# Three global maxima of a quantised feed-forward: crossing the partitions by a TensorE transpose instead of a GpSimd all-reduce

**Profiler page.** One profiled execution on the slowest core, in us unless ns is written; L12 is line 12 of the kernel. 1 busy time (PEld: TensorE's weight loads), 2 busy tenths in 40 slices (PEclk: granted clock), 3 DMA queues, 4 the chain that ended last, 5 costly groups with the idle time before them and its releaser, 6 DMA issues. The chain is left out here.

```text
span 2874.8 us, 46379 instructions
## 1 busy us (share of the span) xinstructions
PE 2587.7 (90%) x16294; PEld 2389.6 (83%) x16294; DVE 1722.6 (60%) x2703; ACT 1326.7 (46%) x2294; POOL 516.4 (18%) x771
## 2 busy tenths in 40 slices
PE   4859999698999999999999999999999696999069
PEld 2548888587999999999999999999999675989057
DVE  7756665434666666666666666666666374258742
ACT  3321111224555565555555555555555344368632
POOL 3211011000111111111112111111111173001600
PEclk8979999899999999999999999999999798999589
DMA  5251222335222223222233222222221161021411
GB/s 133 77 186 57 79 91 71 102 120 166 72 82 74 77 81 100 74 75 82 74 95 90 71 82 73 75 77 83 72 80 53 32 191 45 29 73 69 160 37 52
DMA packets 174621, 245.34 MB, mean 85 GB/s; under 512 B 10795, under 2 KB 139819, under 8 KB 174484
## 3 DMA queue, kind: packets, MB, share of 16 engines
q1 hardware_dynamic: 173332, 236.21, 27.7%
q10 hardware_dynamic: 1152, 7.34, 0.6%
HBM read 197.37 MB, written 46.14 MB: 85 GB/s over the span
## 5 line engine op out<-in xcount | busy, mean ns | idle before, releaser
L120 PE MATMUL psum<-p_wh,p_ch 128*125 128x256 f32 x1536 | 443.0, 288 | 0.9 <-DVE p_kt L1274 0.9
L121 PE MATMUL psum<-p_wl,p_ch 128*125 128x256 f32 x1536 | 431.9, 281 | 0.0
L122 PE MATMUL psum<-p_wh,p_cl 128*125 128x256 f32 x1536 | 431.9, 281 | 0.0
L120 PE MATMUL psum<-p_ch,p_wh 128*128 128x374 f32 (+1 forms) x1024 | 344.4, 336 | 11.4 <-DVE p_cl L1265 11.4
L122 PE MATMUL psum<-p_ch,p_wl 128*128 128x374 f32 (+1 forms) x1024 | 344.0, 336 | 0.0
L1221 ACT ACTIVATE p_p<-psum,p_negm 112x751 f32<-112x751 f32 x256 | 224.9, 884 | 256.5 <-DVE p_negm L1293 256.5
L121 PE MATMUL psum<-p_cl,p_wh 128*128 128x374 f32 (+1 forms) x1024 | 342.7, 335 | 0.0
L1274 DVE TENSOR_TENSOR p_kt<-psum,p_kt 64x376 fp32r<-64x376 f32 (+1 forms) x256 | 140.0, 547 | 261.3 <-ACT p_kt L1204 259.5
L1164 POOL TENSOR_TENSOR p_hold<-p_rinv 112x1 f32<-112x1 f32 x256 | 49.4, 193 | 1343.9 <-DVE p_rinv L1300 1343.8
L120 PEld LDWEIGHTS psum<-p_wh,p_ch 128*125 128x125 f32 x1536 | 285.6, 186 | 1.1 <-DVE p_kt L1274 1.1
L121 PEld LDWEIGHTS psum<-p_wl,p_ch 128*125 128x125 f32 x1536 | 286.1, 186 | 0.0
(11 more groups left out here) (254 smaller groups left out, 5930.0 us busy)
## 6 DMA issues: line engine op xcount, KB each, us to landing
kv_land<-in_ctx_t SPq DMA_DIRECT2D x256, 376.0 KB, 3.3
p_q<-scratch_qT SPq DMA_DIRECT2D x64, 224.0 KB, 3.7
p_wq<-in_w_q SPq DMA_DIRECT2D x24, 384.0 KB, 3.6
scratch_wdq<-p_wt SPq DMA_DIRECT2D x24, 384.0 KB, 2.6
p_xt<-scratch_x SPq DMA_DIRECT2D x10, 896.0 KB, 6.1
kv_wland<-in_wkv SPq DMA_DIRECT2D x8, 1024.0 KB, 10.7
p_ctxn<-in_ctx SPq DMA_DIRECT2D x8, 896.0 KB, 7.9
scratch_x<-p_xt SPq DMA_DIRECT2D x8, 896.0 KB, 4.8
```

The lines of the kernel that those rows point to most:

```text
L120: nc.tensor.matmul(out, a_hi, b_hi, start=first, stop=False)
L121: nc.tensor.matmul(out, a_hi, b_lo, start=False, stop=False)
L122: return nc.tensor.matmul(out, a_lo, b_hi, start=False, stop=last)
```

**Old kernel.**

| what | value |
|---|---|
| median of 3 executions | 2879.86 us (2879.69 to 2883.64) |
| profiled execution, its own time | 2876.84 us |
| profiled execution, span of the trace | 2874.8 us |
| TensorE busy, share of the span | 90% |
| VectorE, ScalarE, GpSimd busy | 60%, 46%, 18% |
| mean granted TensorE clock | 0.949 of full speed |

**Reference program.**

```python
def act_qdq(x):
    qmax = 2.0 ** (ACT_BITS - 1) - 1.0            # 32767
    scale = jnp.maximum(jnp.max(jnp.abs(x)) / qmax, 1e-12)
    return jnp.clip(jnp.round(x / scale), -qmax - 1.0, qmax) * scale
...
x = act_qdq(x)                                    # maximum "y"
up = act_qdq(x @ lpbq_dequant(w_up).T)            # maximum "um"
gate = act_qdq(x @ lpbq_dequant(w_gate).T)        # maximum "g"
sig = fixed_qdq_u16(jax.nn.sigmoid(gate))
gate = act_qdq(gate * sig)                        # maximum "gm"
o = act_qdq(gate * up)                            # maximum "om"
return o @ lpbq_dequant(w_down).T
```

**Change tried.** A new helper, `spread_scale`, takes the place of `overall_scale` for `y`, `gm`, `um` and `om`; `g` keeps the GpSimd all-reduce. (`gm` and `um` stand next to each other, at one place of the kernel.) The column of partition maxima is read 128 times over by a TensorE transpose against the identity, so that all 128 maxima stand in every partition of a PSUM bank; VectorE then reduces along the row. The steps behind that are as before.

```diff
+def spread_scale(nc, m, name, ident, spread, maxima, scale, inverse, factor=None):
+    top, all_top = m.sb(f"{name}_top", [P, 1]), m.sb(f"{name}_all", [P, 1])
+    steps, spread_ready = m.sem(f"{name}_steps"), m.sem(f"{name}_spread")
+
+    def on_tensor(pe):
+        pe.wait_ge(steps, 1)
+        nc.tensor.transpose(spread, top[:, :].broadcast_to([P, P]), ident[:, :]).then_inc(spread_ready, 1)
+
+    def on_vector(dve):
+        v = nc.vector
+        v.tensor_reduce(top[:, :], maxima, AX.X, ALU.max).then_inc(steps, 1)
+        dve.wait_ge(spread_ready, 1)
+        v.tensor_reduce(all_top[:, :], spread, AX.X, ALU.max).then_inc(steps, 1)
+        n = 2
+        dve.wait_ge(steps, n)
...
-        y_pool, y_vector, y_steps = overall_scale(nc, m, "y", ymax[:, :], sy[:, :], iy[:, :])
+        y_tensor, y_vector, y_steps = spread_scale(nc, m, "y", ident, psum[:, 7, 0:P], ymax[:, :], sy[:, :], iy[:, :])
         g_pool, g_vector, g_steps = overall_scale(nc, m, "g", gmax[:, :], sg[:, :], ig[:, :])
...
             def _(pool):
-                y_pool(pool)
                 g_pool(pool)
...
-                act.wait_ge(y_steps, 3)
+                act.wait_ge(y_steps, 4)
...
             def _(pe):
+                y_tensor(pe)
                 with pe.Fori(0, NE // 2) as i:
...
-        u_pool, u_vector, _ = overall_scale(nc, m, "um", umax[:, :], su[:, :], iu[:, :])
-        g_pool, g_vector, _ = overall_scale(nc, m, "gm", g2max[:, :], s2[:, :], i2[:, :])
-        o_pool, o_vector, o_steps = overall_scale(nc, m, "om", omax[:, :], so[:, :], io[:, :], su2[:, :])
+        u_tensor, u_vector, _ = spread_scale(nc, m, "um", ident, psum[:, 6, 0:P], umax[:, :], su[:, :], iu[:, :])
+        g_tensor, g_vector, _ = spread_scale(nc, m, "gm", ident, psum[:, 7, 0:P], g2max[:, :], s2[:, :], i2[:, :])
+        o_tensor, o_vector, o_steps = spread_scale(nc, m, "om", ident, psum[:, 5, 0:P], omax[:, :], so[:, :], io[:, :], su2[:, :])
...
             def _(pool):
-                g_pool(pool)
-                u_pool(pool)
                 for j in range(NI1):
...
-                o_pool(pool)
...
-                act.wait_ge(o_steps, 5)
+                act.wait_ge(o_steps, 6)
...
             def _(pe):
+                g_tensor(pe)
+                u_tensor(pe)
+                o_tensor(pe)
                 pe.wait_ge(w_lo, WS)
```

More of the change, by code:

```diff
@@ L1675, in overall_scale, with phase_project @@
     return on_pool, on_vector, steps
-def phase_project(nc, psum, g_, y_all, d, ymax, umax, g2max):
+def spread_scale(nc, m, name, ident, spread, maxima, scale, inverse, factor=None):
[11 more added lines that the diff above has]
+        dve.wait_ge(steps, n)
+        if factor is not None:
+            v.tensor_tensor(all_top[:, :], all_top[:, :], factor, ALU.mult).then_inc(steps, 1)
+            n += 1
+            dve.wait_ge(steps, n)
+        v.tensor_scalar(scale, all_top[:, :], float(np.float32(1.0) / np.float32(QMAX)), 1e-12, ALU.mult, ALU.max
+                        ).then_inc(steps, 1)
+        dve.wait_ge(steps, n + 1)
+        v.reciprocal(inverse, scale).then_inc(steps, 1)
+        dve.wait_ge(steps, n + 2)
+        if factor is not None:
+            v.tensor_tensor(inverse, inverse, factor, ALU.mult).then_inc(steps, 1)
+            dve.wait_ge(steps, n + 3)
+    return on_tensor, on_vector, steps
+def phase_project(nc, psum, ident, g_, y_all, d, ymax, umax, g2max):
     with Mem(nc, "p6a") as m:
@@ L1875, in _, with phase_mix_down @@
                             ins.then_inc(o_ready, 1)
-def phase_mix_down(nc, psum, g_, u, tg, d, umax, g2max):
+def phase_mix_down(nc, psum, ident, g_, u, tg, d, umax, g2max):
     with Mem(nc, "p6b") as m:
@@ L2015, in _, with phase_quantised_ffn @@
                     ins.then_inc(out_ready, 1)
-def phase_quantised_ffn(nc, psum, tg, ymax, y_all, d):
+def phase_quantised_ffn(nc, psum, ident, tg, ymax, y_all, d):
     with Mem(nc, "p6") as m:
@@ L2021, in phase_quantised_ffn @@
         umax, g2max = m.sb("umax", [P, NI1]), m.sb("g2max", [P, NI1])
-        phase_project(nc, psum, g_, y_all, d, ymax, umax, g2max)
-        phase_mix_down(nc, psum, g_, y_all, tg, d, umax, g2max)
+        phase_project(nc, psum, ident, g_, y_all, d, ymax, umax, g2max)
+        phase_mix_down(nc, psum, ident, g_, y_all, tg, d, umax, g2max)
 def build(nc, d):
@@ L2038, in build @@
         phase_attention_out(nc, psum, ident, tg, ymax, y_all, d)
-        phase_quantised_ffn(nc, psum, tg, ymax, y_all, d)
+        phase_quantised_ffn(nc, psum, ident, tg, ymax, y_all, d)
 SCRATCH = {"x1": [T, D], "x2": [T, D], "qT": [INNER, T], "wdq": [3 * KD, P, FF1], "aT": [INNER, T],
```

**Effect.** The edit saved 0.92% of the run time.

The change made the kernel 27.6 us faster: 2852.20 us by the median (2848.82 to 2855.63, 4 executions) against 2879.78 us (2877.63 to 2883.64, 4 executions), a ratio of 0.9908 (95% interval 0.9889 to 0.9927). The profiled execution of after took 2855.63 us, with a span of 2853.5 us; that is 21.3 us less than the span of before. It was the slowest of the four.

The account below looks back on a forecast made before the run. Where the change acts, nothing was held bound by throughput: engines stand still until a scale is known. The terms 3.7 + 13.4 - 0.6 gave 16.5 us of gain, thus 2863.4 us, between 2859.5 and 2869.0.

Parts of the forecast that it names:

- At `y`, 3.7 us from a wait that would go whole: At `y`, ScalarE's 3.66 us wait for the scale all goes, and the TensorE-bound products behind it move forward with it.
- At `gm` and `um`, 13.4 us from an earlier rounding and from GpSimd not having to come back: At `gm` and `um`, ScalarE's rounding starts 9.0 us earlier; GpSimd's return from the all-reduce saves another 4.4 us.
- It moves forward whole: The mixing behind `gm` and `um`, VectorE's with 66.34 of 72 us busy, moves forward by the whole 13.4 us.
- the step that failed: At `om`, the all-reduce costs only 0.55 us as GpSimd had long been waiting; transpose and row reduction are 0.6 us dearer.
- The feared loss from up tiles that land late, 2.8 us for each of eight,: In the mixing, eight reloaded up tiles each 2.8 us late would lose 22.4 us, giving 2885.8 us; held unlikely.

**Why the kernel gained more than was forecast.**

The main cause of the gain is GpSimd's change-over between its ordinary instructions and the all-reduce across the partitions, not the all-reduce, which itself takes 0.38 us. The rows show it as a pair of configuration instructions and then idle time: 6.3 us ahead of `y`'s all-reduce, 9.7 us ahead of `gm`'s, 6.8 us back to the rounding of the up tiles. The change takes away those that other engines waited for: of the 24.2 us by which the touched stretches shrank from one trace to the other, 21.9 us lie where such a change-over stood, 13.1 at `gm` and `um`, 3.9 at `y` and 4.9 at the kernel's start. The last was not in the forecast. An unread all-reduce put in front of the mixing, with the scales still crossing on TensorE as early as ever, delayed the first mixing product by 12.5 us, and the kernel was only 10.6 us faster than before instead of 27.6 (or 24.4 against later executions of the kernel before, see the sum below).

The Trainium skill, "GPSIMD Engine Reference", section 2.1 (Instruction dispatch), says that the first call to a freshly loaded GpSimd routine pays for a load of about 6 us with no instruction of its own in the profile. The 6.3 us at `y` agree; the 9.7 us at `gm` are longer.

**At `y`, 3.7 us from a wait that would go whole: right.** 3.94 us went in the trace; ScalarE is now held by the first weights' arrival alone. With `y` alone changed the kernel was 3.7 us faster.

**At `gm` and `um`, 13.4 us from an earlier rounding and from GpSimd not having to come back: right.** The first mixing product came 13.11 us earlier after `gm`'s reduction: ScalarE's rounding 8.80 us, where 9.0 was forecast, and GpSimd behind it 4.3 us more, where 4.4 was. With these two alone changed the kernel was 16.7 us faster (ratio 0.9942, 0.9928 to 0.9955), the shorter mixing of the next paragraph included.

**"It moves forward whole" for the mixing (VectorE's products of gate and up, with their maximum): mis-sized by 2.6 us.** The stage did not only move but became shorter, 61.46 us instead of 64.06. All of that lies in VectorE's twelve products, 40.29 us in sum before and 37.69 after; its twelve reductions took 24.24 us in both. A product takes 2.02 us, and up to 4.86 where GpSimd is already at work when it starts. Before, GpSimd came late with four tiles waiting and rounded them in one go; the first two products met this backlog and took 3.42 and 3.09 us, the next two met a later rounding and the splitting of weights and took 2.89 and 3.22. After, the first four products start while GpSimd is idle and take 2.02 us each. GpSimd's roundings that begin during one of them lengthen instead, from 1.68 to 2.00, 2.63, 3.25 and 2.51 us. From these lengths the two engines seem to take turns, the one that comes second waiting for the first; no run tested this by itself. Later products after, four of 4.84 to 4.86 us where before had three, give back part of the gain. The unread all-reduce brought the backlog back, and with it a first product of 3.42 us and 40.18 us for all twelve. The Trainium skill, "GPSIMD Engine Reference", section 1 (Specifications), has GpSimd share VectorE's way to SBUF, with contention for VectorE instructions of two SBUF inputs; the products are such instructions, and the 2.02 and 3.42 us agree with it.

**At `om`, the step that failed.** The prediction saw a crossing that costs 0.55 us, since GpSimd stood ready, and booked its replacement as 0.6 us of loss. The loss was 0.34 us, but this all-reduce was also the last thing that GpSimd did, and the forecast put nothing for what that leaves behind: 4.85 us at the kernel's start. In all eight profiles the kernel's start goes with that: where GpSimd ends with an all-reduce, its first select comes at 10.4 to 10.9 us (five kernels), where it ends with an ordinary instruction, at 1.44 us (three). VectorE waits for GpSimd's constants there, and of the time that the select gains, 9.43 us between the two traces, 4.85 us reach the first normalisation. Both ways were tried: one ordinary instruction behind the last all-reduce, in the kernel before, made it 4.3 us faster (ratio 0.9984, 0.9975 to 0.9993) with no stretch at the maxima shortened; an unread all-reduce at the end of the changed kernel brought the late start back and left 20.4 us of gain. So the change-over back was not absent at `om`; by these runs it is paid at the beginning of the next execution. The rows that would have told of it were in the trace of before, 9.94 us of "issue" ahead of GpSimd's sixth instruction, far from where the change acts. Ahead of that instruction stands a pair of configuration instructions whether the kernel ends with an all-reduce or not; the idle time behind them is there only if it does. That the routine stays loaded from one execution to the next is inferred from this; no row shows a load.

**The sum.** The measured terms are -4.85, -3.94, -13.11, -2.60 and +0.34, together -24.2 us instead of -16.5. By single runs it is much the same: 16.7 us for `gm` and `um`, 3.7 us for `y` and 4.3 us for what GpSimd leaves behind make 24.7 us. The measured 27.6 us have an interval of 21 to 32 us (0.9889 and 0.9927 of 2879.78), which holds both. The last 3 us or so seem to be no gain of the change: in 30 later executions the kernel before had medians of 2876.66 and 2876.61 us, about 3 us below the median of the four that the 27.6 us rest on, and against those the change's 2852.20 us are 24.4 us faster. As the change was not timed again beside them, this is an estimate. Scatter of that size is seen: the stretch from the first normalisation step to `y`'s first reduction, the same instructions in all kernels, ran from 2383.7 to 2390.4 us in the eight profiles.

**The feared loss from up tiles that land late, 2.8 us for each of eight,** did not come: VectorE was busy for 61.73 of 65 us of the mixing, and ScalarE waited 6.7 us for such tiles in all, where it had waited 13.3 us before. No row was named for the 2.8 us.

**What to carry to other kernels.**

Count GpSimd's change-overs, not its all-reduces: look for idle time put down to "issue" ahead of a GpSimd instruction whose kind differs from the one before, and ask who waits behind it, on the way in and on the way back. Look at GpSimd's first rows in the kernel too; if they stand idle, see what GpSimd does last, since one ordinary instruction at the end, under other work, was worth 4.3 us here. And when an engine comes earlier, ask which of two engines is already at work where they meet: here the second one lost the time.

**What was not expected of the hardware.**

An execution's start depended on the kind of GpSimd's last instruction in the kernel: its select came at 1.44 us or at 10.4 to 10.9 us. The change-over was not of one length: 6.3 us at `y`, 9.7 us at `gm`, 9.1 us to the unread all-reduce ahead of the mixing, 6.7 us back to an ordinary instruction at the end, 9.7 us at the start of the kernel before. A 128x128 transpose of a repeated column took 0.47 us with TensorE's granted clock at the lower of its two levels (0.50 of full speed from 2657.5 to 2660 us, 1.2 GHz), where the attention's 112-wide ones had a mean of 0.27 us. In the kernel with only `om` put back on GpSimd one was run at each level: 0.32 us at a granted clock of 1.00 (2.4 GHz), and 0.48 us for the next, 1.3 us later.
